# Halved loads and sums in a layer norm, and a blend moved behind the next scores, in an eight-core transformer layer

## What was changed

In `ln_prep` the two loads of a chunk signal two semaphores. Copy and square are each cut in two, over feature blocks 0 to 15 and 16 to 31 of the 32; the first pair waits for the first load, the second for the second. The first 16 matmuls of the sums wait for the first pair, the other 16 for the second.

```diff
-            g = pr.dma(sem, xf[par][:, 0:16, :], src_r[:, 0:16, i * 128:(i + 1) * 128], wld)
-            g = pr.dma(sem, xf[par][:, 16:32, :], src_r[:, 16:32, i * 128:(i + 1) * 128], [])
-            wsc = [(sem, g)]
+            semb = "xload%d" % (2 + par)
+            g0 = pr.dma(sem, xf[par][:, 0:16, :], src_r[:, 0:16, i * 128:(i + 1) * 128], wld)
+            g = pr.dma(semb, xf[par][:, 16:32, :], src_r[:, 16:32, i * 128:(i + 1) * 128], [])
+            wsc = [(sem, g0)]
...
-            pr.emit("scalar", lambda s, p=par: s.activation(xb[p][:, :, 0:128], xf[p], ACT.Copy), wsc, 1)
+            pr.emit("scalar", lambda s, p=par: s.activation(
+                xb[p][:, 0:16, 0:128], xf[p][:, 0:16, :], ACT.Copy), wsc, 1)
+            sh0 = pr.emit("scalar", lambda s, p=par: s.activation(
+                xb[p][:, 0:16, 128:256], xf[p][:, 0:16, :], ACT.Square), [], 1)
+            pr.emit("scalar", lambda s, p=par: s.activation(
+                xb[p][:, 16:32, 0:128], xf[p][:, 16:32, :], ACT.Copy), [(semb, g)], 1)
             s1l[i] = s1 = pr.emit("scalar", lambda s, p=par: s.activation(
-                xb[p][:, :, 128:256], xf[p], ACT.Square), [], 1)
-            wmm = [("scalar", s1)]
+                xb[p][:, 16:32, 128:256], xf[p][:, 16:32, :], ACT.Square), [], 1)
+            wmm = [("scalar", sh0)]
...
+                w_ = wmm if c == 0 else ([("scalar", s1)] if c == 16 else [])
                 stats[i] = pr.emit("tensor", lambda t, c=c, p=par, ps=ps_st: t.matmul(
                     ps, onesb[:, 0:1], xb[p][:, c, :],
-                    start=(c == 0), stop=(c == NIF - 1)), wmm if c == 0 else [],
+                    start=(c == 0), stop=(c == NIF - 1)), w_,
                     1 if c == NIF - 1 else 0)
```

```diff
                     for kc in (0, 1):
...
+                    if pend_blend is not None:
+                        b, sA, wpar, dgc, hh_ = pend_blend
+                        pend_blend = None
+                        tw = 0
+                        for j in range(2):
+                            pr.emit("tensor", lambda t, b=b, j=j, sA=sA: t.matmul(
+                                PS4[:, j * 128:(j + 1) * 128], wnr[b % 2][:, sA + j, 0:128],
+                                diag[:, j, :], start=True, stop=False),
+                                [("vector", dgc), ("scalar", woutev)] if j == 0 else [], 0)
+                            tw = pr.emit("tensor", lambda t, b=b, j=j, wpar=wpar: t.matmul(
+                                PS4[:, j * 128:(j + 1) * 128], wnr[wpar][:, j, 0:128],
+                                diag[:, 2 + j, :], start=False, stop=True), [], 1)
+                        dg_guard = tw
+                        woutev = pr.emit("scalar", lambda s, hh_=hh_, b=b: s.activation(
+                            wout8[:, hh_, b * 256:(b + 1) * 256], PS4[:, 0:256], ACT.Copy),
+                            [("tensor", tw), ("tensor", womm_prev_grp)], 1)
                     feed(6)
...
-                        tw = 0
-                        for j in range(2):
-                            pr.emit("tensor", lambda t, b=b, j=j, sA=sA: t.matmul(
-                                PS4[:, j * 128:(j + 1) * 128], wnr[b % 2][:, sA + j, 0:128],
-                                diag[:, j, :], start=True, stop=False),
...
+                        pend_blend = (b, sA, wi % 2, dgc, hh)
+                if pend_blend is not None:
...
                 feed(64)
```

More of the change, by code:

```diff
@@ L25 @@
 STREAM_ENG = {"wload0": "sync", "wload1": "sync", "wload2": "sync", "wmisc": "sync",
-              "xload0": "gpsimd", "xload1": "gpsimd", "xstore": "gpsimd",
+              "xload0": "gpsimd", "xload1": "gpsimd", "xload2": "gpsimd", "xload3": "gpsimd", "xstore": "gpsimd",
               "xsta": "gpsimd", "xstb": "gpsimd"}
```

## The computation

```python
x = x + 0.5 * ffn(layernorm(x), W_base, b_base, W_router, A, B)
x = x + attn(layernorm(x), Wq, Wk, Wv, Wo)
x = x + 0.5 * ffn(layernorm(x), W_base, b_base, W_router, A, B)

def layernorm(x):
    m, v = mean(x, -1), var(x, -1)
    return (x - m) / sqrt(v + 1e-5)

# attention: 32 heads of 128, one K and one V for all heads, window 512, step 256
for i in range(0, S, 256):
    a = sigmoid(Q[i:i+512] @ K[i:i+512].T * scale)
    w = (a / a.sum(-1)) @ V[i:i+512]
    # the first half of w is blended with the second half of the window before:
    out[i:i+256] = (1 - alpha) * out[i:i+256] + alpha * w[:256]
    out[i+256:i+512] = w[256:]
```

## Baseline

| | before |
|---|---|
| time, median of 3 runs | 4873.8 us |
| lowest and highest run | 4728.52 and 4885.88 us |
| time of the profiled execution | 4719.8 us |
| span of the profiled execution, slowest core | 4718.3 us |
| TensorE matmul busy, share of the span | 66% |
| ScalarE busy, share of the span | 28% |
| VectorE busy, share of the span | 21% |
| first layer norm with the routing that runs in it (0 to 385 us) | PE busy 133.34 us |
| layer norm of the attention (1067 to 1345 us) | PE busy 85.38, VectorE 138.02, ScalarE 94.08 us of 278.00 us |
| rest of the attention (1345 to 3955 us) | PE busy 1665.66, ScalarE 764.24 us of 2610.00 us |
| last layer norm (3955 to 4215 us) | PE busy 89.58 us of 260.00 us |

### One profiled run, no edit

One profiled execution on the slowest core, in us unless ns is written; L12 is line 12 of the kernel. 1 busy time (PEld: TensorE's weight loads), 2 busy tenths in 40 slices (PEclk: granted clock), 3 DMA queues, 4 the chain that ended last, 5 costly groups with the idle time before them and its releaser, 6 DMA issues.

```text
span 4718.3 us, 40189 instructions; the slowest of 8 cores (4683.7 to 4718.3 us)
## 1 busy us (share of the span) xinstructions
PE 3121.3 (66%) x14804; PEld 1479.6 (31%) x14804; DVE 994.7 (21%) x1698; ACT 1306.4 (28%) x1663; POOL 533.4 (11%) x772
## 2 busy tenths in 40 slices
PE   1438999993346665666656676666666553459998
PEld 1223444442223332223332233322333221224433
DVE  2441111114522220012210022200222100431111
ACT  3222112113313222332323333223333223322221
POOL 0000111111111111200002100012000121001111
PEclk8668999996677877888778887788888687679999
DMA  4225565553444334841127711078311386247775
GB/s 109 76 67 150 171 174 172 173 154 105 113 121 135 111 113 94 148 100 41 45 43 141 147 36 52 21 121 142 76 54 36 71 142 139 72 116 216 207 200 153
DMA packets 647220, 537.35 MB, mean 114 GB/s; under 512 B 33905, under 2 KB 566642, under 8 KB 646770
## 3 DMA queue, kind: packets, MB, share of 16 engines
q0 software_dynamic: 90112, 251.71, 23.0%
q1 hardware_dynamic: 556914, 283.07, 22.9%
HBM read 408.85 MB, written 125.83 MB: 113 GB/s over the span
## 4 chain that ended last, share of the span: by engine, by line
PE 45%; DMA 26%; DVE 11%; ACT 10%; issue 5%; DVEq 1%; POOL 1%; SPq 1%; ACTq 0%; POOLq 0%
PE PS L434 14%; PE PS L594 8%; DMA x2h<-arena 6%; PE PS L726 6%; DMA arena<-wqT 5%; DMA arena<-x2h 4%; DMA out<-arena 4%; ACT arena L266 4%; PE PS L664 3%; DMA arena<-woT 3%; PE PS L691 2%; PE PS L649 2%; DVE arena L671 2%; ACT arena L207 2%; ACT arena L208 2%
## 5 line engine op out<-in xcount | busy, mean ns | idle before, releaser
L434 PE MATMUL PS<-arena 128*128 128x512 bf16 x5120 | 1143.9, 382 | 35.1 <-DVE arena L445 19.5
L266 ACT ACTIVATE arena<-arena 128x512 bf16<-128x512 f32 (+1 forms) x784 | 568.8, 764 | 1082.7 <-PE PS L437 621.2
L726 PE MATMUL PS<-arena 128*128 128x512 bf16 x2048 | 589.7, 452 | 353.4 <-ACT arena L266 353.4
L434 PEld LDWEIGHTS PS<-arena 128*128 128x128 bf16 x5120 | 503.1, 98 | 651.8 <-issue 58.4
L594 PE MATMUL PS<-arena 128*128 128x512 bf16 x2048 | 585.0, 428 | 20.4 <-ACT arena L266 20.2
L726 PEld LDWEIGHTS PS<-arena 128*128 128x128 bf16 x2048 | 220.4, 112 | 722.0 <-issue 582.2
L45 POOL DMA_DIRECT2D x2h<-arena x256 | 217.2, 849 | 1956.6 <-ACT arena L734 1687.7
L734 ACT ACTIVATE arena<-PS 128x512 f32<-128x512 f32 x256 | 153.1, 598 | 663.1 <-PE PS L726 442.9
L671 DVE COPY arena<-PS 128x516 f32<-128x516 f32 (+1 forms) x160 | 94.2, 589 | 1046.8 <-PE PS L664 1046.8
L594 PEld LDWEIGHTS PS<-arena 128*128 128x128 bf16 x2048 | 214.6, 107 | 278.9 <-issue 107.1
L691 PE MATMUL PS<-arena 128*128 128x128 f32 x512 | 128.5, 339 | 230.9 <-DVE arena L686 230.9
(11 more groups left out here) (95 smaller groups left out, 2237.6 us busy)
## 6 DMA issues: line engine op xcount, KB each, us to landing
arena<-wbaseT SPq DMA_DIRECT2D x256, 512.0 KB, 6.5
x2h<-arena POOLq DMA_DIRECT2D x320, 256.0 KB, 4.8
arena<-wqT SPq DMA_DIRECT2D x256, 256.0 KB, 3.3
arena<-woT SPq DMA_DIRECT2D x256, 256.0 KB, 5.4
arena<-xin POOLq DMA_DIRECT2D x24, 1024.0 KB, 10.6
arena<-xin POOLq DMA_DIRECT2D x96, 256.0 KB, 4.8
x1h<-arena POOLq DMA_DIRECT2D x96, 256.0 KB, 2.5
arena<-x1h POOLq DMA_DIRECT2D x24, 1024.0 KB, 9.9
```

Of the source, the lines that this page charges most:

```text
L266: c = pr.emit("scalar", lambda s, si=i % nb, d=dst_bf_ap: s.activation(d, wstage[si], ACT.Copy), wc, 1)
L434: pr.emit("tensor", lambda t, c=c, sl=slot, of=of, t0=t0, n=n: t.matmul(sl, wb[of % 2][:, c, :], xlnb[:, c, t0:t0 + n], start=(c == 0), st ...
L726: mmc = pr.emit("tensor", lambda t, gg=gg, of=of, ts2=ts2, sl=slot: t.matmul(sl[:, 0:512], wqb[of % 2][:, gg, :], wout8[:, gg, ts2 * 512:( ...
```

## Measured

The kernel now needs 2.5% less time.

| | before | after |
|---|---|---|
| ratio, 95% interval | 1 | 0.975 [0.97, 0.98] |
| median of 10 runs | 4807.73 us | 4694.86 us |
| lowest and highest run | 4718.12, 4919.31 us | 4579.72, 4784.46 us |
| span of the profiled execution, slowest core | 4718.3 us | 4611.7 us |

Both kernels ran in turn on one chip. Some runs of either are longer because the four cores of one half of the chip ran at a lower mean granted clock (after the change 0.77 to 0.82 instead of 0.83), so the medians are mixed and the ratio is taken from the other runs.

What follows compares the result with a forecast made beforehand. It took the layer norm's serial chain through one buffer and, in the attention, ScalarE's blend copy before the first sigmoid as binding. Norms 56 us plus 6 us, 62 us, from 4873.8 us gave 4812 us, range 4640 to 4840 us.

Steps and rivals of the forecast that it cites:

- both mechanisms: Layer norm: copy and square start on the first load, and half the sums run under ScalarE's second half; about 4 us per passage.
- The sum: Whole kernel: 56 us from the layer norms plus 6 us from the attention, 62 us off the median of 4873.8 us.
- a gain above 2%: Whole kernel: faster by over 2%, chance 0.16, against 0.79 for within 2% and 0.05 for slower by over 2%.
- The head start of the first load: Layer norm: the first load lands about 2.3 us ahead of the second, so copy and square end about 2.3 us sooner.
- The cost for two more instructions: Layer norm, copy and square: cutting them in two adds two instructions, some 0.3 us off the 2.3 us gained.
- The sums that go under ScalarE: Layer norm: half of the 6.4 us of sums moves under ScalarE's second half, counted as 2 us.
- The fear: Layer norm sums: shorter bursts may run at the lower clock, so the gain was counted as only 2 us.
- The passages: Layer norms: seven loads on the attention norm's chain, scaled from 12 chunks to 28, make 16; 12 x 4 + 4 x 2 = 56 us.
- passages behind the routing: Layer norms behind the routing: data already there, so 4 of the 16 gain only 2 us each.
- the moved blends: Attention: 96 blends placed behind the next scores gain almost nothing, since ScalarE still copies the blend before the first sigmoid.
- windows at the lower clock: Attention: a gain of 6 us was put on windows where TensorE runs at the lower clock.
- 96 us lost to that clock: Attention: TensorE falls to the lower clock more often, 96 windows by 1 us, ending at about 4910 us; slower by over 2%, chance 0.05.

Runs made afterwards that it cites:

- attention's part alone: Only the blends moved behind the next scores, layer norm as before, against the kernel before: ratio 0.9991 [0.9973, 1.0009], attention 2577.6 us.

## Looking back

### Why the prediction was half right

**Main cause.** The kernel got 2.5% faster (ratio 0.975 [0.97, 0.98]), and the part of it that was located is the three layer norms, which got shorter by 102.1 of 941.3 us, 2.2% of the whole. With the norm's part of the change alone the norms took 840.3 us, against 839.2 us with the whole; with the attention's part alone the kernel took 0.9991 [0.9973, 1.0009] of the time before. Two gains add up in the norm. Cutting copy, square and sums in two with the wait for both loads kept gave 56.8 us, because half of the sums runs while ScalarE works on the second half. Starting on the first load with all sums left at the end gave 41.4 us.

The forecast named both mechanisms and that the attention gains nothing, and 4694.86 us lies inside its range of 4640 to 4840 us. That it does owes much to the width of the range, which was taken from the spread of the runs before. The sum was 62 us where the norms alone gave 102.1 us and the medians differ by 112.9 us, and a gain above 2%, which came, was held to be unlikely at 0.16. These steps of it failed or held:

- **The head start of the first load was put at 2.3 us, 2.0 after a cost for more instructions; it is 3.1 us.** The forecast took the difference of the longest and the shortest time from issue to landing among 20 loads, 10.3 - 7.5 us. Each is counted from its own issue, and the second load is issued after the first: an issue takes 1.14 us. From the start of the first issue the copy's data were there after 1.14 + 10.17 = 11.31 us before and after 8.17 us with the change. With the sums left at the end, the passage from issue to the end of the sums was 21.89 us against 25.09 us, so 3.20 us shorter. The cost for two more instructions is in this: four of them took 7.32 us where two took 7.14 us, 0.2 us where the forecast had 0.3.
- **The sums that go under ScalarE were put at 2 us; they are 3.3 us.** That is what the cut with the wait for both loads took out of a passage, 21.75 us against 25.09 us. The fear was that short bursts stay at the lower clock. The first 16 do: 3.57 us at a granted clock of 0.50, the lower level of 1.2 GHz. But they are the hidden ones, and the 32 sums before had a mean clock of only 0.56. What stays behind the last square is the second burst, 2.88 us at a mean granted clock of 0.66 in the passage shown, where 6.37 us stood. These are the sums before and the two bursts after the change (busy time by stretch, clock as the third number from the end):

```profile
1138.18:1144.55 6.37, 6.36 (x32) 3.69 (x32) 0.00 (x0) 0.00 (x0) 0.00 (x0) 0.56 0.99 286
...
1134.89:1138.46 3.57, 3.57 (x16) 1.85 (x17) 3.57 (x1) 3.46 (x2) 0.00 (x0) 0.50 0.02 5
1138.49:1141.37 2.88, 2.86 (x16) 1.64 (x16) 0.58 (x1) 0.00 (x0) 1.75 (x2) 0.66 0.00 0
```

The Trainium skill says in the page Perfetto Trace Analysis, under Optimizing Scalar/DVE Operations, that breaking up the instructions of ScalarE or VectorE may get work done sooner where these engines are not saturated but leave bubbles on others. The runs agree and give a size: ScalarE is busy 28% of the span, and the cut by itself took 56.8 us out of the norms.

- **The passages were counted wrongly.** The forecast took seven loads on the chain of the attention's norm and 28 chunks in all, which made 16. The chunks are 12 + 12 + 8 = 32, and on each of the eight cores the chain before passes 4, 6 and 3 loads in the three norms, 13 in all. At nine more places (5, 1 and 3) it goes through copy, square and sums without waiting for a load. The run with the early start alone bears this out: 13 times 3.20 us is 41.6 us, and the norms lost 41.4 us. With 6.45 us each the 13 passages make 83.9 of the 102.1 us. By this estimate the other 18.2 us fall on the nine places without a load, some of which the chain no longer passes (on the slowest core two instead of five in the first norm); there it follows VectorE's passes over another chunk.
- **That passages behind the routing gain only the sums' part held in kind.** The forecast gave these 2 us instead of 4, because their data are there already. Behind the first routing no load stands ahead of the copy. Before:

```profile
162.38 3.61 ACT arena L207
165.99 3.51 ACT arena L208
...
169.64 5.97 PE PSM L214 x32
```

After:

```profile
146.67 1.90 ACT arena L208
148.57 1.81 ACT arena L210
...
150.51 3.57 PE PSM L221 x16
...
154.11 1.96 PE PSM L221 x16
```

From the start of the copy to the end of the sums that is 175.61 - 162.38 = 13.23 us before and 156.07 - 146.67 = 9.40 us after. At the three such places on the slowest cores 3.1 to 3.8 us were gained, near the 3.3 us of the cut and far from 6.45 us.

- **That the moved blends gain almost nothing held, and so did the reason.** On core 3 TensorE waited 38.8 us less for the diagonals and 25.4 us more for the first sigmoid, on other cores up to 37.8 us more. ScalarE's copy of the blend stood ahead of that sigmoid, and it needs the diagonals and the blend however early the scores are. With that copy emitted behind the sigmoid, and nothing else altered, the attention fell from 2591.7 to 2474.5 us and the kernel, the norms' gain included, to 0.9525 [0.9434, 0.9616] of the time before. The Trainium skill says in the page PSUM — Partial Sum Buffer, under Engine vs sequencer instructions, that ScalarE's queue is strictly first in, first out. The trace agrees: in one window after the change the scores start at 1660.15, the copy at 1663.10 and the sigmoid only behind it, at 1663.38.
- **The lower clock in the attention came, but small.** The forecast had put a gain of 6 us on windows at the lower clock, and held 96 us lost to that clock to be the strongest way to a slower kernel. Before, TensorE's mean granted clock over the attention was 0.81 or 0.82 on the eight cores; after, it was 0.80 on all of them, and the matmuls took 17.1 us more busy time, 1677.9 against 1660.8 us (1673.4 us with the attention's part alone). Together with the longer waits for the sigmoid this left nothing of the shorter waits for the diagonals, but it is far from 96 us: the attention took 2591.7 us with the whole change and 2577.6 us with its own part alone, against 2584.6 us before.

### What to carry to other kernels

In a serial loop through one buffer, write down the passage from the first issue to the last result and count every instruction that waits for a whole tile. Here waiting for each load by itself, and cutting copy, square and sums in halves, took 6.45 of 25.09 us out of it, with no byte and no matmul saved. Count landing times from one common start, not each from its own issue, and count the passages on the chain in the trace rather than from the loop: of 32 chunks only 13 waited there for a load. When a wait of TensorE is filled by moving work, look at what stands next to it in the other engines' order: the moved blends gave nothing until the copy of their result went behind the sigmoid as well, and then the attention lost 117.2 us.

### What the runs showed that was not expected

With fewer waits in TensorE's stream its granted clock was higher as well. Over the first eight heads on core 3 it was 0.79 with the change and 0.85 with the copy of the blend behind the sigmoid, and the same 1645 matmuls took 289.98 us of busy time instead of 307.37. Over the whole attention that is 59.2 of the 117.2 us which this edit gained, where 69 us had been worked out from the waits of single windows alone. That the shorter waits raised the clock is an inference: ScalarE's order was the only thing altered.

The stage of the last base matmuls, which no edit touched, took 462.8 us in the profiled execution with the whole change, 479.3 us before, 476.1 us with the norm waiting for both loads, and 462.8 us with the attention's part alone. In the one profiled execution before, the eight cores range from 457 to 490 us. A difference of 3% in this stage of one execution says nothing by itself.
